# Attention block of a graph network: casts, one evacuation and bias work moved between ScalarE, VectorE and TensorE

### What is the reference?

```python
h = jnp.maximum(_layernorm(x, axis=-1), 0.0)
q, k, v = (h @ W.T + b for W, b in ...)            # 4 heads of 32
scores = jnp.einsum('bhnd,bhjcd->bhnjc', q, kc) / sqrt(32)
scores = jnp.clip(scores, -10.0, 10.0)
scores = jnp.where(mask == 0, -10.0, scores)
attn = jax.nn.softmax(scores, axis=-1)             # over the 128 columns of a chunk
ctx = jnp.einsum('bhnjc,bhjcd->bhnd', attn, vc)
out = ctx @ Wo.T + bo
out = out + h
out = layernorm(out) * gamma + beta
x = x + out
```

### What does the change do?

The numbers of the units in which ScalarE makes bias rows and biases the residual are changed. The high part of the reciprocals is cast by ScalarE, and VectorE subtracts the rest between two clips; the rows of the first group are turned back one unit later. ScalarE evacuates the second half of k. The residual and the bias of the output for the first 512 queries are added by TensorE in the bank of the product, from hT with the bias added, in place of two VectorE operations; statistics and normalization then read that bank. `R` of group 2, unit 1, stands behind the context of unit 13, and the jobs of the end have other banks.

```diff
-HT_BO_AT = 7
-NBIAS_AT = 8
+SUMS_AT = (5, 9, 13)
+HT_BO_AT = (12, 13)
+NBIAS_AT = (7, 10, 11, 14)
...
-        act.activation(self.x[:, t, :], self.x[:, t, :], ACT.Identity, bias=self.minus_mr[:, t:t + 1],
+        act.activation(self.x[:, t, :], self.att.z(t), ACT.Identity, bias=self.minus_mr[:, t:t + 1],
...
         for g in range(3):
             u = QC * (g + 1) + 1
             self.at[u] += [("sumsT", g, 0)]
-            self.late[u] += [("rows", g, 0)]
             if g == 0:
-                self.at[u + 1] += [("R", g, 0), ("R", g, 1)]
+                self.at[u + 1] += [("rows", g, 0)]
+                self.late[u + 1] += [("R", g, 0), ("R", g, 1)]
                 self.at[u + 2] += [("R", g, 2)]
                 self.at[u + 3] += [("R", g, 3)]
                 continue
+            self.late[u] += [("rows", g, 0)]
             for i in range(QC):
-                if (g, i // 2) != (2, 1):
+                if (g, i) == (2, 1):
+                    self.late[14] += [("R", g, i)]
+                elif (g, i // 2) != (2, 1):
                     self.at[u + 1 + i // 2] += [("R", g, i)]
...
-        last = [6, 7, 6, 7, 4, 2, 7, 6, 4, 2, 3]
+        last = [6, 7, 6, 6, 4, 6, 4, 6, 4, 2, 6, 7, 4, 2, 3]
...
-CONTEXT_OUT = {("R", 2, 3): UNITS - 2, ("R", 3, 0): UNITS - 1, ("O", 1, 0): UNITS}
+CONTEXT_OUT = {("sumsT", 3, 0): UNITS - 2, ("R", 3, 0): UNITS - 1, ("O", 1, 0): UNITS}
...
-            return self.hb[:, t, :]
+            return self.res(("O", 0, 0))[:, t * F:(t + 1) * F]
...
-            eng.wait_ge(self.z_made, t + 1)
+            eng.wait_ge(self.work_full, self.jobs.full(("O", 0, 0)))
...
-        pe.wait_ge(self.hT_bo, 1)
+        pe.wait_ge(self.hT_bo, 1 + t // HALF_TILES)
...
-            pe.wait_ge(self.rec_split, 2 * k + 2)
+            pe.wait_ge(self.rec_split, k + 1)
...
             for t in range(width // P):
+                z = self.z(start // P + t)
+                if k == 0:
+                    self.tensor_residual(pe, t)
                 for s in range(HALF // width):
                     at = s * width + t * P
-                    z = dst[:, t * P:(t + 1) * P] if k == 0 else self.z(start // P + t)
                     last = pe.matmul(z, self.total[:, k, at:at + P], w["later"][:, LATER["wo"]],
-                                     start=(k == 0 and s == 0), stop=(k == 1 and (s + 1) * width == HALF))
+                                     start=False, stop=(k == 1 and (s + 1) * width == HALF))
                 if k == 0:
                     rows = self.part[:, part_number(*SOURCE) % PARTS, t * P:(t + 1) * P]
                     last = pe.matmul(z, rows, w["later"][:, LATER["wo"]], start=False, stop=True)
...
-        self.wait_used(pe, ("rows", 4, 0))
+        self.wait_used(pe, ("R", 3, 1))
...
-        if kind in ("turn", "q", "setup", "rows"):
+        if kind in ("turn", "q", "setup", "rows") or (kind, k) == ("k", 1):
...
+        elif kind == "k" and k == 1:
+            act.activation(self.qkT["k"][:, HALF:N], self.res(job), ACT.Identity,
+                           bias=self.first[:, FIRST["bk"]]).then_inc(self.work_used[self.jobs.bank(job)], 1)
...
-    def scalar_hT_bo(self, act):
-
-
-        act.wait_ge(self.work_full, self.jobs.full(("q", 1, 0)))
+    def scalar_hT_bo(self, act, k):
+
+
+        half = slice(k * HALF, (k + 1) * HALF)
+        act.wait_ge(self.work_full, self.jobs.full(("v", 1, 0)))
         act.wait_ge(self.w["later_here"], 16)
-        act.activation(self.hT[:, HALF:N], self.hT[:, HALF:N], ACT.Identity,
+        act.activation(self.hT[:, half], self.hT[:, half], ACT.Identity,
                        bias=self.w["later"][:, LATER["boc"]]).then_inc(self.hT_bo, 1)
...
+        self.scalar_job(act, ("k", 1, 0))
...
-            if u == HT_BO_AT:
-                self.scalar_hT_bo(act)
-            if NBIAS_AT <= u < NBIAS_AT + NT - NBIAS_LATE:
-                self.scalar_nbias(act, u - NBIAS_AT)
+            if u in HT_BO_AT:
+                self.scalar_hT_bo(act, u - HT_BO_AT[0])
+            if u in SUMS_AT:
+                self.scalar_high(act, SUMS_AT.index(u))
+            if u in NBIAS_AT:
+                self.scalar_nbias(act, NBIAS_AT.index(u))
             if u < UNITS:
                 for j in self.jobs.at[u] + self.jobs.late[u]:
                     self.scalar_job(act, j)
+        self.scalar_high(act, 3)
         for t in range(HALF_TILES):
             self.z_norm.scalar_zn(act, t)
+        act.wait_ge(self.z_norm.zn_made, HALF_TILES)
+        act.sem_inc(self.work_used[self.jobs.bank(("O", 0, 0))], 1)
         self.scalar_sums(act, UNITS - 1)
         self.scalar_job(act, ("rows", 3, 0))
         self.scalar_context(act, UNITS - 1)
+        self.scalar_high(act, 4)
         self.scalar_job(act, ("rows", 4, 0))
         for t in range(NT - NBIAS_LATE, NT):
...
             n = GROUPS[k][1]
+            if k > 0:
+                dve.wait_ge(self.rec_split, k)
             dve.reciprocal(self.rec[:, :, :, 0:n],
                            res.rearrange("p (t h i) -> p t h i", t=HALF_TILES, h=HEADS)[:, :, :, 0:n]).then_inc(used, 1)
-            self.vector_split(dve, k)
-        elif kind == "O" and k == 1:
+        elif kind == "O":
             return
...
-        else:
-            start, width, _, _ = PIECES[k]
-            tiles = slice(start // P, (start + width) // P)
-            dve.wait_ge(self.hb_made, k + 1)
-            dve.tensor_tensor(self.hb[:, tiles, :], rows[:, 0:width // P, :], self.hb[:, tiles, :],
-                              ALU.add).then_inc(self.z_made, width // P)
-            dve.wait_ge(self.z_made, (start + width) // P)
-            dve.sem_inc(used, 1)
 
     def vector_add(self, dve, g, i):
 
@@ -1569,32 +1580,31 @@
         total = self.total[:, (0, 0, 1, 0)[g], :]
         dve.tensor_tensor(total, total, self.part[:, n % PARTS, :], ALU.add).then_inc(self.added, 1)
 
-    def vector_split(self, dve, g):
-
+    def rec_halves(self, g):
         n = GROUPS[g][1]
         cols = self.recT[:, g % 2, :, :].rearrange("p t (h s i) -> p t h s i", h=HEADS, s=2)
-        high, low = cols[:, :, :, 0, 0:n], cols[:, :, :, 1, 0:n]
-        self.wait_used(dve, ("sumsT", g, 0))
+        return cols[:, :, :, 0, 0:n], cols[:, :, :, 1, 0:n], self.rec[:, :, :, 0:n]
+
+    def scalar_high(self, act, g):
+
+        high, _, rec = self.rec_halves(g)
+        self.wait_used(act, ("sumsT", g, 0))
         if g == 0:
-            dve.wait_ge(self.rec_cleared, 1)
+            act.wait_ge(self.rec_cleared, 1)
         if g >= 2:
-            dve.wait_ge(self.work_full, self.jobs.full(("rows", g - 2, 0)))
-        dve.tensor_copy(high.bitcast(F32R), self.rec[:, :, :, 0:n]).then_inc(self.rec_split, 1)
-        dve.wait_ge(self.rec_split, 2 * g + 1)
-        dve.tensor_tensor(low, self.rec[:, :, :, 0:n], high, ALU.subtract).then_inc(self.rec_split, 1)
-
-    def vector_hb(self, dve, k):
-
-        tiles = slice(HALF_TILES * k, HALF_TILES * (k + 1))
-        dve.wait_ge(self.norm.y_made, HALF_TILES * (k + 1))
-        dve.wait_ge(self.w["later_here"], 16)
-        bo = self.w["later"][:, LATER["bo"]].rearrange("p (o f) -> p o f", o=1).broadcast_to([P, HALF_TILES, F])
-        dve.scalar_tensor_tensor(out=self.hb[:, tiles, :], in0=self.y[:, tiles, :], scalar=0.0, in1=bo, op0=ALU.max,
-                                 op1=ALU.add).then_inc(self.hb_made, 1)
+            act.wait_ge(self.work_full, self.jobs.full(("rows", g - 2, 0)))
+        act.activation(high.bitcast(F32R), rec, ACT.Copy).then_inc(self.rec_high, 1)
+
+    def vector_low(self, dve, g):
+
+        high, low, rec = self.rec_halves(g)
+        dve.wait_ge(self.rec_high, g + 1)
+        dve.tensor_tensor(low, rec, high, ALU.subtract).then_inc(self.rec_split, 1)
...
+        dve.wait_ge(self.w["later_here"], 16)
...
-        self.vector_job(dve, ("k", 1, 0))
...
-                for p in range(2):
-                    self.vector_clip(dve, u + 1, p)
+                self.vector_clip(dve, u + 1, 0)
+                if u in SUMS_AT:
+                    self.vector_low(dve, SUMS_AT.index(u))
+                self.vector_clip(dve, u + 1, 1)
...
-            if u == 1:
-                self.vector_hb(dve, 0)
...
         self.vector_add(dve, 2, 2)
+        self.vector_low(dve, 3)
         self.vector_first_x(dve)
         job("sumsT", 4, 0)
         job("R", 2, 3)
+        self.vector_low(dve, 4)
         job("R", 3, 0)
         job("R", 3, 1)
```

More of the change, by code:

```diff
@@ L110, in __init__ @@
         self.rstd_made = c.sem(f"{tag}_rstd_made")
-        self.y_made = c.sem(f"{tag}_y_made")
+        if y is not None:
+            self.y_made = c.sem(f"{tag}_y_made")
         self.by_act = by_act
@@ L115, in __init__ @@
             self.minus_mr_made = c.sem(f"{tag}_minus_mr_made")
-            self.y_relu_made = c.sem(f"{tag}_y_relu_made")
+            if y is not None:
+                self.y_relu_made = c.sem(f"{tag}_y_relu_made")
     def vector_stats(self, dve, t):
@@ L1159, in __init__ @@
```

(5 more changed lines are left out.)

### What does the profiler show before the change?

One profiled execution on the slowest core, in us unless ns is written; L12 is line 12 of the kernel. 1 busy time (PEld: TensorE's weight loads), 2 busy tenths in 40 slices (PEclk: granted clock), 3 DMA queues, 4 the chain that ended last, 5 costly groups with the idle time before them and its releaser, 6 DMA issues.

```text
span 234.7 us, 4708 instructions; the slowest of 8 cores (233.9 to 234.7 us)
## 1 busy us (share of the span) xinstructions
PE 219.1 (93%) x1706; PEld 169.9 (72%) x1706; DVE 187.9 (80%) x447; ACT 164.8 (70%) x302; POOL 24.5 (10%) x55
## 2 busy tenths in 40 slices
PE   6888999999999899899997999999999999989991
PEld 6643433445464597799995899988888888779991
DVE  2579999998989988899998999750795634799866
ACT  2249988899957776699965789856405323789993
POOL 6300022000001023000031000220000000000053
PEclk9999999999999999999999999999999999999998
DMA  6998365023400000000000000000000000000003
GB/s 123 250 341 293 111 186 158 1 92 112 158 0 3 1 3 0 0 3 0 1 4 0 3 0 0 3 1 0 6 0 0 0 3 0 0 0 3 0 4 89
DMA packets 4759, 11.46 MB, mean 49 GB/s; under 512 B 384, under 2 KB 2432, under 8 KB 4608
## 3 DMA queue, kind: packets, MB, share of 16 engines
q1 hardware_dynamic: 4736, 11.15, 15.8%
HBM read 10.63 MB, written 0.52 MB: 48 GB/s over the span
## 4 chain that ended last, share of the span: by engine, by line
PE 52%; DVE 22%; issue 12%; ACT 12%; POOL 1%; DVEq 0%; ACTq 0%; POOLq 0%
PE psum L967 12%; DVE gat_y L326 7%; ACT att_wt L1386 5%; PE psum L1304 5%; PE psum L646 4%; PE psum L798 3%; PE psum L1328 3%; DVE gat_t L353 3%; PE psum L1345 3%; PE psum L1333 3%; PE psum L637 3%; PE psum L993 2%; PE psum L257 2%; PE psum L1271 2%; ACT gat_pr L507 1%
## 5 line engine op out<-in xcount | busy, mean ns | idle before, releaser
L1510 DVE SCALAR_TENSOR_TENSOR att_wt<-att_wt,clip_high 128x1024 f32<-128x1024 f32 x32 | 37.7, 1219 | 0.2
L1386 ACT ACTIVATE att_wt<-psum,bounds 128x1024 f32<-128x1024 f32 x32 | 33.9, 1114 | 5.2 <-PE psum L1304 5.0
L353 DVE CUSTOM_DVE_ANT_0 gat_t<-gat_y,gat_s2quarter 128x1024 f32<-128x1024 f32 x24 | 29.4, 1226 | 3.5 <-ACT gat_pr L507 0.5
L967 PE MATMUL psum<-fc_H,clip_high 128*128 128x257 f32 x128 | 29.5, 380 | 0.0
L967 PEld LDWEIGHTS psum<-fc_H,clip_high 128*128 128x128 f32 x128 | 23.7, 190 | 3.2 <-issue 0.2
L326 DVE SCALAR_TENSOR_TENSOR gat_y<-gat_s2row,gat_H,nbias 128x1024 f32<-128x1024 f32 (+1 forms) x20 | 21.2, 1059 | 0.9 <-ACT gat_s2row L307 0.9
L507 ACT ACTIVATE gat_pr<-gat_t,gat_minus_max 128x1024 f32<-128x1024 f32 x16 | 18.4, 1149 | 3.2 <-DVE gat_minus_max L353 3.2
L1304 PE MATMUL psum<-att_qT,att_kT 32*128 32x256 f32 (+1 forms) x192 | 18.3, 480 | 1.6 <-ACT att_wt L1386 1.0
L141 POOL TENSOR_TENSOR ln_rstd<-ln_var_eps,minus_half 128x2 f32<-128x2 f32 (+1 forms) x13 | 10.2, 781 | 77.0 <-DVE ln_var_eps L128 77.0
L911 ACT ACTIVATE fc_ev<-psum,fc_rden 128x256 f32<-128x256 f32 x8 | 3.8, 473 | 20.3 <-DVE fc_rden L859 20.3
L599 PE MATMUL psum<-ident,gat_pr 128*128 128x128 f32 x128 | 16.8, 274 | 1.3 <-ACT gat_pr L507 1.3
(11 more groups left out here) (181 smaller groups left out, 423.5 us busy)
## 6 DMA issues: line engine op xcount, KB each, us to landing
adj<-in_adjT SPq DMA_DIRECT2D x8, 512.0 KB, 7.4
adj<-in_adj SPq DMA_DIRECT2D x8, 512.0 KB, 3.3
later<-in_later SPq DMA_DIRECT2D x1, 1418.5 KB, 13.8
x<-in_x SPq DMA_DIRECT2D x2, 256.0 KB, 3.4
out_x<-x SPq DMA_DIRECT2D x4, 128.0 KB, 1.9
first<-in_first SPq DMA_DIRECT2D x1, 257.0 KB, 5.3
```

What stands on the lines that cost most here:

```text
L353: dve.tensor_tensor_reduce(self.m["t"][:, t % 2, :], self.m["y"][:, t % 2, :], self.m["s2quarter"][:], -STEEP, HIGHEST, ALU.add, ALU.min, ...
L967: last = pe.matmul(self.acc(t), self.prT[:, j, t * P:(t + 1) * P], self.H[:, j, 2:W2 + 3], start=(j == 0), stop=(j == NT - 1))
L1386: act.activation(self.wt[:, u % WT_RING, 2 * p:2 * p + 2, :], self.scores[:, 2 * p:2 * p + 2, :], ACT.Exp, bias=self.w["minus_clip"][:], s ...
L1510: dve.scalar_tensor_tensor(out=wt, in0=wt, scalar=LOWEST_WEIGHT, in1=high, op0=ALU.max, op1=ALU.min).then_inc(self.wt_made, 1)
```

### What were the times without the change?

| What | Value |
|---|---|
| median of 3 runs | 236.58 us |
| profiled execution, its own time | 236.5 us |
| its span (slowest of 8 cores; all 233.9 to 234.7) | 234.7 us |
| busy: TensorE, VectorE, ScalarE | 219.1, 187.9, 164.8 us |
| busy from 56 to 64 us: TensorE, VectorE, ScalarE | 7.69, 7.89, 7.95 of 8 us |
| busy from 72 to 80 us: TensorE, VectorE, ScalarE | 7.36, 7.69, 5.42 of 8 us |
| start of the exponentials of units 6 to 11 | 34.77, 38.86, 42.46, 45.84, 49.84, 53.84 us |
| start of the exponentials of units 12 to 15 | 57.45, 61.05, 64.43, 70.33 us |
| end of the last clip of the loop | 75.03 us |
| first product of the next layer (line 257) | 89.12 us |
| cast of the high part, 128 x 64, on VectorE | 0.20 us |

### Did it help?

The edit cost 1.4% of the run time.

The kernel after took 239.95 us (median of 4 runs, 239.74 to 240.18) against 236.59 us before (4 runs beside it): 3.36 us or 1.4% slower, ratio 1.014 with a 95% interval of 1.0127 to 1.0153. The profiled execution has a span of 238.1 us on its slowest core (237.1 to 238.1 over the eight), before 234.7 us; the granted TensorE clock was 0.995 to 1.000 on every core, as before. All ratios use fast executions alone: one of the four of the kernel with the residual put back on VectorE was slow (272.0 us, four cores at a granted clock of 0.82 to 0.84), and without it that kernel's median is 238.96 us in place of 239.01.

What follows compares the result with a forecast made beforehand. The prediction took a loop of exponentials and scores, at least 3.38 us a unit, to bound attention; terms -0.6 + 0.4 + 0.4 + 0.5 + 0.6 + 1.0 + 0.1 + 0.8 gave about +3.2 us, partly absorbed: 239.3 us, range 235.4 to 241.0.

Steps and rivals of the forecast that it cites:

- unit 8, rid of its bias row: Attention, units 8 and 9: each loses a 1.14 us bias row; unit 8 can fall back by 0.6 us, unit 9 cannot.
- first group's later rows: Attention, first group: transposes wait for casts on ScalarE behind the exponentials; +0.4 us through the later reciprocal rows.
- second group's wait for the cast: Attention, second group: the rows' transposes wait for casts now on ScalarE behind the exponentials; +0.5 us.
- unit 7's bias row: Attention, unit 7: gets a bias row of 1.14 us for an addition of 0.72 us; +0.4 us.
- unit 12's bias addition: Attention, unit 12: 0.72 us more on ScalarE beside sums and context; +0.6 us.
- in unit 13 the transposes would start about 1.0 us later: Unit 13: after exponentials end at 66.55, 0.72 us of bias, cast and subtraction delay the transposes of 66.74; +1.0 us.
- 0.9 us of residual tiles: Output product: four residual tiles on TensorE cost some 0.9 us against 0.84 us saved on VectorE; +0.1 us net.
- the row of unit 14 and the tail's cast: End of attention: unit 14's bias row precedes the last sums, the tail's cast waits behind a product; +0.5 to 1 us.
- may be absorbed: Whole sum: of the about +3.2 us of losses, half a microsecond may be absorbed.
- The way to the other side: VectorE leads from 69 to 80 us, ScalarE work fills idle time, shorter units 8 and 9 stay: 235.4 us; 0.26 faster.

### Why was the prediction right?

The forecast was 239.3 us, slower, from a sum of small steps read off the timeline of before; 239.95 us came out. Most steps held; one was mis-sized by 0.8 us, and two that were too large by 0.25 and 0.4 us made up for most of it. That the sum of the steps, 3.2 us, lies so near the 3.29 us of the timeline is therefore in part luck. The stated range, 235.4 to 241.0 us, took in both directions; what bears the account out are the steps and the runs, not the total.

The main cause of the 3.36 us is the move of the casts of the reciprocals' high part from VectorE to ScalarE. With the casts put back on VectorE, and the first group's rows turned back one unit earlier again, the kernel took 237.75 us, 2.20 us less. The cast stands on ScalarE behind the unit's exponentials, and TensorE, whose scores the next exponentials need, waits for it: 1.06 us of the gain lay in the third group, 0.34 us in the second, 0.33 us in the tail. The other 0.42 us lay in the first group, where TensorE did not wait for the cast and the later rows are the likelier cause; these were not put back alone. The second cause is the residual on TensorE: with that alone put back the kernel took 239.01 us, 0.94 us less, and the bias addition in unit 12 that it needs cost another 0.20 us. With all of this put back the kernel took 236.84 us, 0.2 us above the kernel before.

Point by point:

- That unit 8, rid of its bias row, would fall back by 0.6 us, and unit 9 would not: right. Over unit 8 the exponentials stood 4.00 us apart and now 3.39 us; over unit 9 they stood 4.00 us apart and now 4.45 us, and 4.11 us with the casts put back.
- That the first group's later rows would cost 0.4 us and the second group's wait for the cast 0.5 us: right in size, 0.42 and 0.45 us. Of the 0.45 us 0.34 went away with the casts.
- That unit 7's bias row would cost 0.4 us, and unit 12's bias addition 0.6 us: right in direction, too large. They cost 0.15 and 0.20 us. The lengths were added up and the 1.26 us between two pairs of exponentials taken off; but ScalarE starts an instruction 0.11 us before the one ahead of it has ended (the sums at 64.19 us, the bias addition ending at 64.30), so that by the timeline of before it had 0.28 and 0.40 us to spare in these two places.
- That in unit 13 the transposes would start about 1.0 us later within their step, since ScalarE comes to the cast only behind exponentials and bias: right. They started 3.29 us after the exponentials of unit 14 began and before 2.31 us; TensorE idled for 1.02 us ahead of them. With the cast put ahead of the bias addition the wait was 0.46 us, so the bias addition was about half of it.
- That the 0.9 us of residual tiles would be paid back by 0.84 us saved on VectorE: this step failed, and is the term that was mis-sized, +0.1 us against a measured 0.94 us. The 0.9 us was right (0.22 us a tile), though the 0.61 us for two tiles that it was taken from only sets a bound of 1.2 us. The setting off was wrong: it treats tiles and addition as one path. The next exponentials wait for TensorE's scores, which stand right behind the product, before the change too (ScalarE idle for 1.81 us until them), and VectorE's addition is not ahead of them. The chain of waits of before went through VectorE from 69 to 80 us, but TensorE was busy for 12.00 of the 12.00 us from 66 to 78. Two engines led side by side: the tiles added to one were paid in full, and the work taken from the other bought nothing, as the stretch from the exponentials of unit 15 to the last copy of the sums took 7.95 us with the residual on TensorE and 7.94 us with it on VectorE (the casts on VectorE in both). In the kernel before, with its bias rows in their old places, the residual was not moved alone.
- That the row of unit 14 and the tail's cast would cost 0.5 to 1 us: right, 0.53 us up to the last copy of the sums and 0.32 us behind it. The 0.32 us are the cast's, as they vanish with the cast back on VectorE; the 0.53 us are not, as the same step took 7.94 us with casts and residual put back and 7.95 us in the kernel after. What in the rest of the change costs them, the row of unit 14 or the later spreading of the third group's second reciprocals, stays open.
- The forecast half a microsecond that "may be absorbed" was not: the sum by the steps of the trace is 3.29 us.

The way to the other side that was named, a faster kernel since VectorE leads in the tail and ScalarE's idle time takes up the work, did not come. VectorE's load fell by 2.5 us over the span, but behind the unit's last clip it was idle for 2.42 us in one piece, waiting for TensorE's output product.

The second k's evacuation by ScalarE cost nothing that can be seen: it took 0.69 us at 16.16 us, where ScalarE had waited for scores before.

### What carries over to other kernels?

Moving a small operation to an emptier engine pays only if that engine reaches it in time: look at what stands ahead of it in that engine's order, not at the engine's load. Here a cast of 0.20 us that followed its input at once became one of 0.29 us behind 1.2 us of other work, and the engine that leads waited for it. And before work is handed to an engine because the chain goes elsewhere, read that engine's busy time in the same stretch: a chain names one of several that may lead together.

### What did the runs show of the hardware?

The cast of 128 x 64 to fp32r took 0.25 to 0.29 us on ScalarE and 0.20 to 0.21 us on VectorE, so it grew by moving, apart from the wait.

Instructions that follow each other at once on ScalarE overlap in the timeline: the sums' copy started 0.11 us before the bias addition ahead of it had ended, the context's copy 0.11 us before the sums' copy had, the exponentials 0.12 us before the context's copy had. A sum of lengths is too long by that much for each.

The normalization of the four first tiles on ScalarE became shorter when its source moved from SBUF to PSUM: 1.49 us in place of 1.65 us for four, 0.04 us each. The page "VectorE: DVE Perf Modes" of the Trainium skill (section The TRN2 errata — SBUF-src ops pay a fixed extra latency per instruction) says that ScalarE pays a fixed extra time on operations that read SBUF, 224 cycles against 172 from PSUM; at its 1.2 GHz that is an estimate of 0.04 us each, and the trace agrees. The stretch that it lies in, up to the last copy of the sums, took 7.95 us with the PSUM source and 7.94 us without it, so the gain bought nothing.
